# Clearing and loading the third score stack during the expert mixture, and clearing two rows by DMA

## The chip, the core and the metric

The kernel runs on one NeuronCore of a Trainium2 chip. The metric is the device time of one execution in microseconds (us), lower is better. The core has TensorE (PE, with its weight loads PEld), VectorE (DVE), ScalarE (ACT), GpSimd (POOL) and SyncE (SP), which issues most DMAs. The engines run side by side, each in its own program order, and meet at semaphores.

## The reference, cut to what matters

One transformer block on 1024 tokens of width 256. After a layer norm it adds two branches to the residual: causal attention with 16 heads of width 16, and a mixture of 8 experts with top-2 routing.

```python
xn = layernorm(x)                                   # [1024, 256]
# attention: per head h, with Qf, Kf scaled and partly swapped by w_std, w_rec
scores = Qf @ Kf.T / sqrt(16)                       # causal
attn   = softmax(scores) @ V  ->  @ W_proj.T
# mixture: cw[t, e] are the two kept router weights of a token, else 0
g, u = xn @ gate_w[e], xn @ up_w[e]                 # 8 experts, width 128
y    = sum_e cw[:, e] * ((silu(g) * u) @ down_w[e])
out  = x + attn + y
```

## The kernel before

The program has four stages: a **preparation** (norm, transposes, projections, router), the **mixture**, the **attention**, and a short end. Every stage is written out by hand for each engine; there is no scheduler.

**The mixture** (`MIXU`) has 16 units f = 0 to 15: expert e = f // 2, half of the tokens f % 2. PE does the gate product (line 1041), the up product (line 1041), and the down product of unit f - 2 (line 1053). ACT takes the tanh of the gate (line 604). DVE multiplies the gate (`mix_gate`, line 791) and the up part (`mix_up`, line 798). POOL multiplies by the router weight (line 468, "the weighting"), DVE rounds the product (`mix_high`, line 805), and POOL computes the rounding rest (line 473, "the rest"). In DVE's order `mix_high(f - 1)` stands in unit f, between `mix_gate(f)` with some maxima and `mix_up(f)`. Ahead of the weighting of an even unit POOL also splits the weights of the next expert (lines 451 and 452, "the split"). SP brings in the router weights of each unit, spread over all partitions (`spread_weight`, line 354); from f = 3 on it waits for the weighting of unit f - 3 first.

**Attention** works on 4 groups g of 4 heads, each in 12 units (`ATTU`). The operands of a group's scores lie in a pair of *stacks*, `qst[g % 3]` and `kst[g % 3]`: three pieces of 16 rows per head in rows 0 to 47 and 64 to 111, brought in by 12 DMAs (`load_stack`, lines 323 and 329). Rows 48, 49 and 112, 113 of `qst` take the negated row maxima later (`load_row`, line 345); the rows of `kst` beside them hold ones. All rows that no DMA fills must be zero in `qst`. Groups 0 and 3 share stack 0.

In attention unit i PE computes score tiles (line 1091), and between them the *row scores* (line 1019), whose maxima DVE takes for a later group (lines 817 and 822); then the product of the unit before with V (`values`, line 1108). ACT takes the exponential (line 622). On diagonal tiles POOL cuts the upper triangle away (`keep_causal`, line 483), two selects a unit; `values` waits for them. The row scores of a group are spread over the twelve units from the last three units of the group two before; those of group 0 and the first of group 1 stand in the mixture.

**The memory of the third stack.** `q_stack2` and `k_stack2` belong to the `late` allocation, which begins where the `early` one begins: over `wqk_raw`, `wvr_raw`, `warm`, `pj_raw`, `wT` and the first bytes of `eraw`. All engines that use `late` tiles first wait for the last down product (`late_free`, line 301). Then POOL clears `q_stack2` and sets `k_stack2` to ones (`clear_stack`, lines 400 and 401), ahead of the first `keep_causal`, and SP loads the stack (line 379). When group 1 begins, POOL clears the whole of `qst[0]` again (line 512), and SP loads group 3 behind that.

Of the kernel before, what the change touches and what calls it, by code (L numbers as in the profile page):

```python
# [23 lines left out]
P = 128  # L24
# [5 lines left out]
HALF = 512  # L30
# [97 lines left out]
    return hh % 2 * (GH // 2) + hh // 2  # L128


def thirds(items):
    items, n = list(items), len(items)
    return [items[n * k // 3:n * (k + 1) // 3] for k in range(3)]
# [44 lines left out]
def block_kernel(nc, x, small, w_qk, w_vr, w_pj, w_exp, out):  # L178
    with ExitStack() as ctx:
# [34 lines left out]
        with ExitStack() as early:  # L214
            def eb(name, shape, dt=F32):
                return sb(name, shape, dt, early)
            wqk_raw = eb("wqk_raw", [P, CC, 2 * C])
            wvr_raw = eb("wvr_raw", [P, CC, C + E])
            warm = eb("warm", [P, HALF], BF16)
            pj_raw = eb("pj_raw", [P, G, C])  # L220
            cwT = wqk_raw[0:E, :, :].rearrange("e k c -> e (k c)")
            wT = [eb(f"wT_{n}", [P, CC, 3 * C + E], F32R) for n in ("hi", "lo")]
            eraw = eb("eraw", [P, 4, 2 * C + C])
            egu = [[eb(f"gate_up_{n}{b}", [P, 2 * C], F32R) for n in ("hi", "lo")] for b in range(2)]
            edn = [[eb(f"down_{n}{b}", [P, C], F32R) for n in ("hi", "lo")] for b in range(3)]
            act_t = [eb(f"act_t{b}", [P, HALF]) for b in range(3)]
            act_s = [[eb(f"act_{n}{b}", [P, HALF], F32R) for n in ("hi", "lo")] for b in range(2)]
            cwb = [eb(f"cwb{b}", [P, HALF]) for b in range(3)]
# [74 lines left out]
        @block.sync  # L303
        def _(sp):
            for i in range(3):
                sp.dma_start(xs[:, 2 * i:2 * i + 2, :], x[:, 2 * i:2 * i + 2, :]).then_inc(x_in[i], 16)
            def load_experts(i):

                if i >= 2:
                    sp.wait_ge(ew_lo, 2 * (i - 1))  # L310
                sp.dma_start(eraw[:, 2 * i % 4:2 * i % 4 + 2, :], w_exp[:, 2 * i:2 * i + 2, :]).then_inc(exp_in[i], 16)

            sp.dma_start(wqk_raw[:, :, :], w_qk).then_inc(wqk_in, 16)
            load_experts(0)
            load_experts(1)
            sp.dma_start(pj_raw[:, :, :], w_pj).then_inc(wproj_in, 16)
            sp.wait_ge(prep_mm, LAST_X + 1)
            sp.dma_start(xs[:, :, :], x).then_inc(res_in, 16)

            def load_q(g, i, r):  # L320

                at, src = r * HEADROWS + i * HD, (2 * g + r) * HD
                sp.dma_start(qst[g % 3][at:at + HD, 2 * r:2 * r + 2, :].bitcast(F32),  # L323
                             qT[SPLIT3[i][0]][src:src + HD, :, :].bitcast(F32)).then_inc(stack_in[g], 16)

            def load_k(g, i, r):

                at, src = r * HEADROWS + i * HD, (2 * g + r) * HD
                sp.dma_start(kst[g % 3][at:at + HD, :, :].bitcast(F32),
                             kT[SPLIT3[i][1]][src:src + HD, :, :].bitcast(F32)).then_inc(stack_in[g], 16)  # L330

            def load_stack(g, parts=range(3)):

                for i in parts:
                    for r in range(2):
                        load_q(g, i, r)
                        load_k(g, i, r)

            def load_row(g):

                sp.wait_ge(max_used, (g + 1) * NMAX)
                for r in range(2):
                    for i in range(2):
                        at = r * HEADROWS + STK + i
                        sp.dma_start(qst[g % 3][at:at + 1, 2 * r:2 * r + 2, :].bitcast(F32),
                                     negm[g % 2][i][r * 2 * TT:(r + 1) * 2 * TT, :].bitcast(F32)).then_inc(row_in[g], 16)

            def spread_weight(f):

                e, hf = MIXU[f]  # L350
                if f >= 3:
                    sp.wait_ge(act_w, f - 2)
                src = cw_dram[e:e + 1, hf * HALF:(hf + 1) * HALF]
                sp.dma_start(cwb[f % 3][:, :], src.partition_broadcast(P)).then_inc(cwb_in[f % 3], 16)

            sp.wait_ge(stack_set, 2)
            sp.wait_ge(prep_lo, lows(unit[("qk", 1, 1)]))
            for i in range(3):
                for r in range(2):
                    load_q(0, i, r)  # L360
            sp.wait_ge(cw_out, 16)
            for f in range(3):
                spread_weight(f)
            sp.wait_ge(prep_lo, lows(unit[("qk", 3, 1)]))
            for i in range(3):
                for r in range(2):
                    load_k(0, i, r)
            for f in range(3, len(MIXU)):
                spread_weight(f)
                if f == 3:  # L370
                    load_experts(2)
                if 5 <= f < 8:
                    load_stack(1, [f - 5])
                if f == 8:
                    load_experts(3)
            load_row(0)
            late_free(sp)
            sp.wait_ge(stack_set, 3)
            load_stack(2)
            for g in range(1, G):  # L380
                load_row(g)
                if g + 2 < G:
                    sp.wait_ge(stack_set, 3 + g)
                    load_stack(g + 2)
            for i in range(3):
                sp.wait_ge(out_done, i + 1 + i // 2)
                sp.dma_start(out[:, 2 * i:2 * i + 2, :], xs[:, 2 * i:2 * i + 2, :]).then_inc(out_in, 16)
            sp.wait_ge(out_done, 6)
            sp.dma_start(out[:, 7:8, :], xs[:, 7:8, :]).then_inc(out_in, 16)
            sp.wait_ge(out_in, 5 * 16)  # L390

        @block.gpsimd
        def _(pool):
            def ones_stack(b):

                pool.memset(kst[b][:, :, :].bitcast(F32), 1.0).then_inc(stack_set, 1)

            def clear_stack(b):

                pool.memset(qst[b][:, :, :].bitcast(F32), 0.0)  # L400
                pool.memset(kst[b][:, :, :].bitcast(F32), 1.0).then_inc(stack_set, 1)


# [59 lines left out]
            for f, (e, hf) in enumerate(MIXU):  # L463
                if hf == 0 and 1 <= e < E - 1:
                    split_expert(e + 1)
                pool.wait_ge(cwb_in[f % 3], 16 * (f // 3 + 1))
                pool.wait_ge(up_used, f + 1)
                pool.tensor_tensor(act_t[f % 3][:, :], act_t[f % 3][:, :], cwb[f % 3][:, :],  # L468
                                   ALU.mult).then_inc(act_w, 1)
                if f == len(MIXU) - 1:  # L470
                    break
                pool.wait_ge(act_hi, f + 1)
                pool.tensor_tensor(act_s[f % 2][1][:, :], act_t[f % 3][:, :], act_s[f % 2][0][:, :],  # L473
                                   ALU.subtract).then_inc(act_lo, 1)
            late_free(pool)
            clear_stack(2)

            def keep_causal(n):

# [20 lines left out]
            def place_output(m):  # L500

                g, hf = m // 2, m % 2
                pool.wait_ge(o_step, 5 * m + 5)
                if m == 4:
                    pool.wait_ge(stack_in[3], 16 * STACK_DMAS)
                pool.tensor_copy(o_s[g][:, hf * HALF:(hf + 1) * HALF], onrm[m % 2][:, :]).then_inc(o_done, 1)

            for n in range(G * NATT):
                if n == NATT:
                    pool.wait_ge(st_mm, entries_before(NATT))  # L510
                    pool.wait_ge(stack_set, 3)
                    pool.memset(qst[0][:, :, :].bitcast(F32), 0.0).then_inc(stack_set, 1)
                    pool.wait_ge(stack_set, 4)
                if on_diagonal(n):
                    keep_causal(n)
                if n >= 3 and (n - 3) % NATT in HALF_ENDS and half_of(n - 3) < 2 * G - 2:
                    weigh_output(half_of(n - 3))
                if n >= 5 and (n - 5) % NATT in HALF_ENDS and half_of(n - 5) < 2 * G - 2:
                    place_output(half_of(n - 5))
# [440 lines left out]
        def _(pe):  # L960

            def keep_warm(n):

                for _ in range(n):
                    nc.tensor.matmul(bank[7][:, :], warm[:, 0:P], warm[:, :], start=True, stop=True)

            pe.wait_ge(warm_set, 1)
            keep_warm(20)
# [41 lines left out]
            def row_scores(g, i):  # L1010

                qt, k0, wc, w, piece, heads = MAXU[i]
                if i == 0:
                    pe.wait_ge(stack_in[g], 16 * STACK_DMAS)
                before = MAX_BANK[g * NMAX + i][1]
                if before >= 1:
                    pe.wait_ge(max_used, before)
# [181 lines left out]
```

## Time and profile before

| | us |
|---|---|
| median of 3 runs | 255.84 (255.04 to 256.8) |
| the profiled execution | 258.25 |
| its span, first to last instruction | 256.4 |
| mean granted TensorE clock | 0.978 of full speed |

In the span PE is busy for 238.0 us, DVE for 174.9, POOL for 125.9 and ACT for 115.9. The mixture ends and attention begins near 124 us. A time in the profile counts from the first instruction; "idle before" is time in which an engine stood still ahead of an instruction, with what released it. A granted clock of 1.00 is 2.4 GHz, one of 0.50 is 1.2 GHz.

### The profile page before, as it was taken

To read this page: it belongs to the slowest core of one execution; us is meant where nothing else is said; L and a number is where in the kernel's file an instruction comes from. 1 tells how busy PE (TensorE), PEld (TensorE's weight loads), DVE (VectorE), ACT (ScalarE), POOL (GpSimd) and SP (SyncE) were. 2 spreads that over 40 slices of the span, in tenths; PEclk is the share of its full clock that TensorE was granted. 3 is DMA by queue.
4 is the path that set the end of the run, shared out by engine and by line. 5 is a ranking of instruction groups with operands and counts; after the bars stand their busy time and mean duration, and the time that the engine had idled before them with its cause. 6 is when DMAs were issued, how large, how long until landed. Compare 5 with 4: busy or idle time off the path is not lost.

```text
span 256.4 us, 4016 instructions
## 1 busy us (share of the span) xinstructions
PE 238.0 (93%) x1359; PEld 158.2 (62%) x1359; DVE 174.9 (68%) x515; ACT 115.9 (45%) x235; POOL 125.9 (49%) x171
## 2 busy tenths in 40 slices
PE   8769999899999999999879999999999999999981
PEld 2349876688788888787536545555555453566541
DVE  2995765477777677885938998899988992116043
ACT  2147854220220302000326657676575678785830
POOL 8268962947585575744651623556104460263100
PEclk9989999999999999999958999999999999999999
DMA  6922049977931103100069100591000000001102
GB/s 200 403 75 106 0 79 227 255 144 125 175 154 42 57 27 82 45 1 3 1 98 133 17 4 1 82 144 26 5 3 0 0 0 9 0 0 51 33 4 83
DMA packets 6982, 18.55 MB, mean 72 GB/s; under 512 B 1704, under 2 KB 2216, under 8 KB 6064
## 3 DMA queue, kind: packets, MB, share of 16 engines
q1 hardware_dynamic: 6368, 17.57, 30.4%
q10 hardware_dynamic: 592, 0.71, 0.8%
q8 instruction: 11, 0.18, 0.3%
q14 instruction: 11, 0.09, 0.1%
HBM read 10.77 MB, written 1.08 MB: 46 GB/s over the span
## 4 chain that ended last, share of the span: by engine, by line
PE 54%; DVE 19%; POOL 7%; DMA 5%; ACT 5%; issue 4%; SPq 4%; DVEq 0%; ACTq 0%
PE banks L1108 12%; PE banks L1091 10%; PE banks L1041 10%; PE banks L1019 10%; DVE banks L822 6%; PE banks L1053 5%; DVE mx L817 4%; PE banks L1127 3%; DMA k_stack<-kT_hi 3%; DMA xs<-in_x 2%; ACT prob L622 2%; PE banks L1001 2%; SPq L323 2%; ACT act_t L604 1%; POOL q_stack L457 1%
## 5 line engine op out<-in xcount | busy, mean ns | idle before, releaser
L622 ACT ACTIVATE prob<-banks 128x512 f32<-128x512 f32 (+2 forms) x160 | 77.4, 558 | 43.9 <-PE banks L1091 43.6
L1019 PE MATMUL banks<-k_stack,q_stack 128*128 128x512 f32 (+3 forms) x192 | 63.2, 363 | 2.8 <-DMA k_stack<-kT_hi 1.0
L822 DVE CUSTOM_DVE_ANT_0 banks<-banks,mask_w 128x128 f32<-128x128 f32 (+3 forms) x128 | 59.5, 511 | 2.9 <-PE banks L1019 2.4
L1091 PE MATMUL banks<-q_stack,k_stack 128*128 128x512 f32 (+2 forms) x160 | 59.7, 411 | 0.2 <-DVE xs L868 0.2
L483 POOL TENSOR_SCALAR_AFFINE_SELECT prob<-prob 128x256 f32<-128x256 f32 x64 | 25.2, 406 | 56.5 <-ACT prob L622 55.9
L1091 PEld LDWEIGHTS banks<-q_stack,k_stack 128*128 128x128 f32 x160 | 29.1, 191 | 33.0 <-ACT prob L622 22.3
L817 DVE TENSOR_REDUCE mx<-banks 128x1 f32<-128x512 f32 x64 | 41.7, 683 | 7.2 <-PE banks L1019 7.0
L1108 PE MATMUL banks<-prob,v_aug 128*32 128x512 f32 (+3 forms) x384 | 42.0, 510 | 2.7 <-issue 1.8
L1019 PEld LDWEIGHTS banks<-k_stack,q_stack 128*128 128x128 f32 x192 | 35.4, 193 | 13.6 <-DVE mx L822 5.1
L473 POOL TENSOR_TENSOR act_lo<-act_t,act_hi 128x512 fp32r<-128x512 f32 x15 | 19.3, 1288 | 27.5 <-DVE act_hi L805 27.5
L604 ACT ACTIVATE act_t<-banks 128x512 f32<-128x512 f32 x16 | 9.6, 598 | 46.1 <-PE banks L1041 46.0
L1041 PE MATMUL banks<-xnT_hi,gate_up_hi 128*128 128x512 f32 x64 | 25.6, 401 | 0.3
L1041 PE MATMUL banks<-xnT_hi,gate_up_lo 128*128 128x512 f32 x64 | 25.2, 394 | 0.0
L1041 PE MATMUL banks<-xnT_lo,gate_up_hi 128*128 128x512 f32 x64 | 25.2, 394 | 0.0
L791 DVE SCALAR_TENSOR_TENSOR act_t<-act_t,banks 128x512 f32<-128x512 f32 x16 | 11.0, 687 | 19.3 <-ACT act_t L604 19.3
L468 POOL TENSOR_TENSOR act_t<-act_t,cwb 128x512 f32<-128x512 f32 x16 | 20.7, 1292 | 5.9 <-DMA cwb<-cw_scratch 5.9
L1053 PE MATMUL banks<-down_hi,act_hi 128*128 128x256 f32 x64 | 18.3, 285 | 0.7 <-POOL act_lo L473 0.4
L1053 PE MATMUL banks<-down_lo,act_hi 128*128 128x256 f32 x64 | 18.1, 283 | 0.0
L1053 PE MATMUL banks<-down_hi,act_lo 128*128 128x256 f32 x64 | 18.1, 282 | 0.0
L822 DVE DVE_READ_ACCUMULATOR2_ANT mx<- 128x1 f32 x128 | 17.8, 139 | 0.0
L1108 PEld LDWEIGHTS banks<-prob,v_aug 128*32 128x32 f32 x384 | 7.8, 109 | 15.5 <-issue 7.2
L887 DVE STREAM_TRANSPOSE oturn<-oraw 128x512 f32<-128x512 f32 x7 | 5.0, 712 | 13.6 <-ACT oraw L611 13.6
(152 smaller groups left out, 342.7 us busy)
## 6 DMA issues: line engine op xcount, KB each, us to landing
cwb<-cw_scratch SPq DMA_DIRECT2D x16, 256.0 KB, 3.6
eraw<-in_w_exp SPq DMA_DIRECT2D x4, 768.0 KB, 8.1
q_stack<-qT_hi SPq DMA_DIRECT2D x16, 128.0 KB, 4.5
k_stack<-kT_hi SPq DMA_DIRECT2D x16, 128.0 KB, 5.2
xs<-in_x SPq DMA_DIRECT2D x1, 1024.0 KB, 4.6
q_stack<-qT_lo SPq DMA_DIRECT2D x8, 128.0 KB, 5.2
k_stack<-kT_lo SPq DMA_DIRECT2D x8, 128.0 KB, 5.4
xs<-in_x SPq DMA_DIRECT2D x3, 256.0 KB, 4.9
```

The source lines that it names most:

```text
L468: pool.tensor_tensor(act_t[f % 3][:, :], act_t[f % 3][:, :], cwb[f % 3][:, :], ALU.mult).then_inc(act_w, 1)
L473: pool.tensor_tensor(act_s[f % 2][1][:, :], act_t[f % 3][:, :], act_s[f % 2][0][:, :], ALU.subtract).then_inc(act_lo, 1)
L483: pool.affine_select(out=part, in_=part, compare_op=ALU.is_ge, fill=0.0, base=0, pattern=[[0, 2], [1, P]], channel_multiplier=-1).then_inc ...
L604: nc.scalar.activation(act_t[f % 3][:, :], GATEB[:, :], ACT.Tanh, scale=0.5).then_inc(th_done, 1)
L622: nc.scalar.activation(prob[n % 3][:, heads[0]:heads[-1] + 1, 0:w], STB[s % 4][:, 0:len(heads) * w].rearrange("p (h q) -> p h q", h=len(he ...
L817: ins = nc.vector.tensor_reduce(mx[g % 2][:, piece, slot(heads[0]), qt:qt + 1], max_bank(g, i)[:, 0:w], AX, ALU.max)
L822: ins = nc.vector.tensor_tensor_reduce(src, src, mask_w[:, HALF - w:HALF], 1.0, MASKED, ALU.add, ALU.max, mx[g % 2][:, piece, slot(hh), qt ...
L1019: ins = nc.tensor.matmul(max_bank(g, i)[:, j * wc:(j + 1) * wc], qst[g % 3][:, slot(hh), qt * P:(qt + 1) * P], kst[g % 3][:, hh // 2, k0:k ...
L1041: ins = nc.tensor.matmul(b[:, :], egu[e % 2][a][:, at + c * P:at + (c + 1) * P], xnT[z][:, c, hf * HALF:(hf + 1) * HALF], start=(c == 0 an ...
L1053: ins = nc.tensor.matmul(MIXB[tt // 2][:, (tt % 2) * C:(tt % 2 + 1) * C], act_s[f % 2][a][:, t * P:(t + 1) * P], edn[e % 3][z][:, :], star ...
L1091: nc.tensor.matmul(STB[s % 4][:, 0:len(heads) * w].rearrange("p (h q) -> p h q", h=len(heads)), kst[g % 3][:, heads[0] // 2, kt * P:(kt + ...
L1108: ins = nc.tensor.matmul(PVB[hh * PAD:(hh + 1) * PAD, q0 - hf * HALF:HALF], vaug[:, kt, g * GH + hh, :], prob[n % 3][:, hh, 0:w], start=(k ...
```

## The change

The array `warm` grows by 832 bytes per partition, so that the first five early arrays fill exactly the memory of `q_stack2` and `k_stack2`, and no part of the expert buffers lies there. POOL clears `q_stack2` in four pieces, one behind the rest of each of the units 3 to 6, and sets `k_stack2` to ones behind that of unit 7. SP waits for this after it has issued the router weights of unit 8, and loads the stack in three parts of four DMAs, behind the router weights of units 9, 10 and 11. The clearing between mixture and attention is gone. For group 3, two DMAs copy two zero rows of the other half of stack 0 over the rows of the old maxima, ahead of the 12 loads; the clearing of the whole of `qst[0]` on POOL is gone.

```diff
-            warm = eb("warm", [P, HALF], BF16)
+            warm = eb("warm", [P, HALF + 416], BF16)
...
+            def clear_rows(g):
+                for r in range(2):
+                    at, clear = r * HEADROWS + STK, (1 - r) * HEADROWS + STK
+                    sp.dma_start(qst[g % 3][at:at + 2, 2 * r:2 * r + 2, :].bitcast(F32),
+                                 qst[g % 3][clear:clear + 2, 2 * r:2 * r + 2, :].bitcast(F32)).then_inc(stack_in[g], 16)
...
                 if f == 8:
                     load_experts(3)
+                    sp.wait_ge(stack_set, 3)
+                if 9 <= f < 12:
+                    load_stack(2, [f - 9])
             load_row(0)
-            late_free(sp)
-            sp.wait_ge(stack_set, 3)
-            load_stack(2)
             for g in range(1, G):
                 load_row(g)
                 if g + 2 < G:
-                    sp.wait_ge(stack_set, 3 + g)
+                    sp.wait_ge(st_mm, entries_before(g * NATT))
+                    clear_rows(g + 2)
                     load_stack(g + 2)
...
+                if f == 3:
+                    pool.wait_ge(prep_mm, len(PREP))
+                    pool.wait_ge(pj_lo, 2)
+                    pool.wait_ge(cw_out, 16)
+                if 3 <= f < 7:
+                    pool.memset(qst[2][:, f - 3, :].bitcast(F32), 0.0)
+                if f == 7:
+                    ones_stack(2)
             late_free(pool)
-            clear_stack(2)
...
             for n in range(G * NATT):
-                if n == NATT:
-                    pool.wait_ge(st_mm, entries_before(NATT))
-                    pool.wait_ge(stack_set, 3)
-                    pool.memset(qst[0][:, :, :].bitcast(F32), 0.0).then_inc(stack_set, 1)
-                    pool.wait_ge(stack_set, 4)
...
-                    nc.tensor.matmul(bank[7][:, :], warm[:, 0:P], warm[:, :], start=True, stop=True)
+                    nc.tensor.matmul(bank[7][:, :], warm[:, 0:P], warm[:, 0:HALF], start=True, stop=True)
```

The waits of PE and POOL on `stack_in[3]` count the two further DMAs.

## Rows read from the trace of the kernel before

**Rows 1.** The page, part 2: granted TensorE clock in 40 equal slices

```profile
PEclk9989999999999999999958999999999999999999
```

**Rows 2.** Stretches: length, busy us (and instructions) of PE, PEld, DVE, ACT, POOL; PEclk, DMA

```profile
124.09:159.22 35.13, 32.66 (x177) 17.39 (x177) 28.10 (x89) 20.25 (x41) 14.68 (x23) 0.90 0.33 46
159.22:190.49 31.27, 30.61 (x189) 16.56 (x185) 28.03 (x90) 20.30 (x42) 13.22 (x25) 1.00 0.38 53
130.04:137.66 7.62, 7.62 (x39) 3.92 (x39) 3.56 (x12) 2.98 (x6) 1.84 (x5) 0.60 0.97 138
163.59:168.48 4.89, 4.89 (x38) 2.64 (x39) 4.53 (x13) 3.13 (x8) 3.18 (x7) 1.00 0.96 144
```

**Rows 3.** The chain that ended last, in order: start us, us, what

```profile
28.70 3.58 POOL q_stack L457 x4
32.28 1.76 POOL k_stack L396
...
65.07 0.50 PE banks L1019
...
162.84 0.61 ACT oraw L611
```

**Rows 4.** Timeline, all engines, at the mixture's end: start us, us, what, idle before

```profile
123.96 3.52 POOL L400 MEMSET q_stack<- 128x4096 f32 x1 [3.01 <-PE banks L1053]
...
124.66 2.16 ACT L622 ACTIVATE prob<-banks 128x512 f32<-128x512 f32 x4 [7.98 <-PE banks L1091]
...
129.18 1.48 POOL L483 TENSOR_SCALAR_AFFINE_SELECT prob<-prob 128x256 f32<-128x256 f32 x4
...
130.04 1.93 PE L1108 MATMUL banks<-prob,v_aug 128*32 128x512 f32 x8 [1.83 <-issue]
```

**Rows 5.** Stretches around falls of the granted clock, columns as in rows 2

```profile
126.00:128.20 2.20, 1.80 (x8) 1.00 (x7) 2.20 (x10) 1.20 (x3) 2.20 (x2) 1.00 0.00 0
...
129.30:136.10 6.80, 6.06 (x25) 3.10 (x26) 2.00 (x4) 1.58 (x3) 2.17 (x6) 0.50 0.85 119
...
16.85:20.06 3.21, 3.21 (x13) 2.67 (x12) 3.14 (x7) 1.66 (x5) 3.05 (x6) 0.50 0.63 219
8.30:9.80 1.50, 0.03 (x1) 0.06 (x1) 1.36 (x7) 0.00 (x0) 0.00 (x0) 1.00 1.02 427
```

**Rows 6.** Timeline of POOL in the mixture

```profile
61.65 1.29 POOL L468 TENSOR_TENSOR act_t<-act_t,cwb 128x512 f32<-128x512 f32 x1
...
72.52 1.29 POOL L468 TENSOR_TENSOR act_t<-act_t,cwb 128x512 f32<-128x512 f32 x1
...
80.04 1.28 POOL L473 TENSOR_TENSOR act_lo<-act_t,act_hi 128x512 fp32r<-128x512 f32 x1 [2.88 <-DVE act_hi L805]
...
83.22 1.29 POOL L468 TENSOR_TENSOR act_t<-act_t,cwb 128x512 f32<-128x512 f32 x1
...
86.91 1.29 POOL L468 TENSOR_TENSOR act_t<-act_t,cwb 128x512 f32<-128x512 f32 x1
```

**Rows 7.** Timeline of DVE in the mixture

```profile
63.33 0.42 DVE L805 CAST act_hi<-act_t 128x512 fp32r<-128x512 f32 x1
...
74.12 0.42 DVE L805 CAST act_hi<-act_t 128x512 fp32r<-128x512 f32 x1
...
85.17 0.42 DVE L805 CAST act_hi<-act_t 128x512 fp32r<-128x512 f32 x1
...
88.88 0.69 DVE L791 SCALAR_TENSOR_TENSOR act_t<-act_t,banks 128x512 f32<-128x512 f32 x1 [1.33 <-ACT act_t L604]
89.96 0.42 DVE L805 CAST act_hi<-act_t 128x512 fp32r<-128x512 f32 x1
```

**Rows 8.** Line 354 (spread of the router weights): time from issue to landing

```profile
DMA to landing us min/median/max: 3.0/3.6/7.1
```

**Rows 9.** Timeline of POOL where group 1 begins

```profile
158.13 3.53 POOL L512 MEMSET q_stack<- 128x4096 f32 x1 [8.53 <-PE banks L1091]
```

**Rows 10.** Timeline of SP's queue: first load of group 3

```profile
161.68 0.53 SPq L323 DMA_DIRECT2D q_stack<-qT_hi  x1
```

More of the change, by code:

```diff
@@ L128, in slot, with stack_dmas @@
     return hh % 2 * (GH // 2) + hh // 2
+def stack_dmas(g):
+    return STACK_DMAS + (2 if g >= 3 else 0)
 def thirds(items):
@@ L394, in ones_stack @@
             def ones_stack(b):
-                pool.memset(kst[b][:, :, :].bitcast(F32), 1.0).then_inc(stack_set, 1)
-            def clear_stack(b):
-                pool.memset(qst[b][:, :, :].bitcast(F32), 0.0)
                 pool.memset(kst[b][:, :, :].bitcast(F32), 1.0).then_inc(stack_set, 1)
@@ L504, in place_output @@
                 if m == 4:
-                    pool.wait_ge(stack_in[3], 16 * STACK_DMAS)
+                    pool.wait_ge(stack_in[3], 16 * stack_dmas(3))
                 pool.tensor_copy(o_s[g][:, hf * HALF:(hf + 1) * HALF], onrm[m % 2][:, :]).then_inc(o_done, 1)
             for n in range(G * NATT):
-                if n == NATT:
-                    pool.wait_ge(st_mm, entries_before(NATT))
-                    pool.wait_ge(stack_set, 3)
-                    pool.memset(qst[0][:, :, :].bitcast(F32), 0.0).then_inc(stack_set, 1)
-                    pool.wait_ge(stack_set, 4)
                 if on_diagonal(n):
@@ L1013, in row_scores @@
                 if i == 0:
-                    pe.wait_ge(stack_in[g], 16 * STACK_DMAS)
+                    pe.wait_ge(stack_in[g], 16 * stack_dmas(g))
                 before = MAX_BANK[g * NMAX + i][1]
```

## The prediction

> **What bounds the kernel now.** I read three views. The granted clock in slices first [rows 1]: two places are below full speed, the end of the loading and the slices where the mixture ends. Then the stretch view, which sets like beside like [rows 2]: group 0 of attention, from its first score tile at 124.09 to that of group 1 at 159.22, takes 35.13 us; group 1, the same twelve units, takes 31.27 us. Group 0 even has less to do (one normalisation fewer, eleven V products instead of twelve) and is 3.86 us longer. Of the excess, the piece from the first V product to the first tile of unit 4 shows most: 7.62 us at clock 0.60 against 4.89 us at 1.00 for the same units of group 1.
>
> The timeline says why [rows 4]. Unit 0 is on the diagonal, so its V product waits for two selects on POOL. POOL stands first in the clearing of stack 2, from 123.96 until the selects begin at 129.18. The exponentials that the selects need were ready at 126.82 (124.66 + 2.16). PE therefore stood still for 1.83 us before 130.04. Then the clock fell: at 0.50, the 1.2 GHz level, from 129.30 to 136.10 [rows 5].
>
> The rest is shared between engines. In the mixture PE is nearly always busy, yet the chain passes from DVE's maxima to the row score at 65.07 [rows 3], so a late DVE makes PE late. In attention DVE is busy 28.03 of 31.27 us in group 1. POOL has room on average, but in program order, and that is where the change pays.
>
> **Part 1: the clearing leaves the transition.** Without 5.2 us of clearing, POOL is free when the second pair of exponentials ends at 126.82. Two selects run in the four-select row of 1.48 us, so 0.4 us behind the last pair is enough: ready at 127.25, earlier than PE's last tile before the stop, which ends at 130.04 - 1.83 = 128.21. What is late next is PE's own queue, and the whole idle time goes: **-1.83 us**.
>
> **Part 2: the clock.** I take the fall to follow from that stop. Without it the stretch after the first V product runs as in group 1: 7.62 - 4.89 = **-2.73 us**. The bound from the other side is 0, the fall coming anyway (a rival below).
>
> **Part 3: what the rest of group 0 gives back.** From unit 4 to its end group 0 takes 159.22 - 137.66 = 21.56 us, group 1 takes 190.49 - 168.48 = 22.01 us. In the slow stretch DVE was idle over half the time (3.56 of 7.62 us busy); when that idle time is gone, DVE may hold group 0 back as it does group 1. Between 0 and +0.45; I take **+0.25**, the middle, since group 1's extra normalisation accounts for some. Group 0 would last 35.13 - 4.31 = 30.8 us, with DVE at 28.10 of it, 91%; group 1 runs at 90%, so that is possible but leaves nothing further.
>
> **Part 4: the clearing enters the mixture.** Four clears of 1024 columns took 3.58 us, 0.90 each; the ones took 1.76 [rows 3]. Each runs behind the rest of its unit and delays the weighting of the next. The delay matters only if the rounding on DVE, which follows that weighting, gets late. So I compare the end of a weighting (POOL) with the start of its rounding (DVE) [rows 6, 7]:
> - Behind units 4 and 6 the next weighting is an odd unit's, with no split ahead; there POOL waits nearly 3 us for DVE, as in the 2.88 us before the rest of unit 7. This hides 0.90 each; were that cover gone, each would cost 0.90.
> - Unit 3: the weighting of unit 4 ends at 61.65 + 1.29 = 62.94, its rounding starts at 63.33: room 0.39. A clear of 0.90 delays DVE by 0.5. That is the place where the chain runs from DVE to PE at 65.07 [rows 3], so I count it whole.
> - Unit 5: 72.52 + 1.29 = 73.81 against 74.12, room 0.31: DVE 0.6 late. The maximum behind it frees a score bank that PE takes at once; whole again.
> - Unit 7: 83.22 + 1.29 = 84.51 against 85.17, room 0.66: the ones make DVE 1.1 late. But DVE waits 1.33 us for the tanh soon after, at 88.88, and in between PE's row scores use a bank freed before. I count nothing; at most 1.1.
>
> Sum **+1.1 us**, bounds 0 and +2.2. A gain is excluded: POOL only gets more to do here, and the 12 loads add SP issues.
>
> **Part 5: SP's queue.** Behind the router weights of unit 8, SP now waits for the ones. Queued behind that wait are the weights of units 9 to 15, the 12 loads and the row loads; POOL's weighting waits for the weights. The ones are done at 80.04 + 1.28 + 1.76 and the 1.1 of delay, 84.2. Unit 9's weights then take a median 3.6 us to land [rows 8]: 87.8. Their weighting began at 86.91 before; with the PE delay of 1.1 and POOL's own lateness it is due near 89.1, and its rounding (89.96 before) leaves room until 89.8. So **0**, with 2.0 us in hand. Units 10 and 11 have four issues ahead of them, about 0.6 each, but POOL reaches unit 10 only behind a split and a further unit. SP was far ahead before; it is now nearly in step.
>
> **Part 6: no price.** The clearing of stack 0 at 158.13 to 161.66 held only selects [rows 9]; the V product behind them waited for ACT to empty the output bank, which ran at 162.84 to 163.45 [rows 3]. Removing it gives 0. The loads of group 3 left at 161.68, behind this clearing [rows 10]; they now can leave when the last scores of group 0 are done, about 158.1 (what released the clearing), and two more issues of about 0.6 us fit in the 3.5 us. If their landing were late, group 1's last three units would wait; nothing points to it. The larger `warm` lengthens one clear ahead of the first input's landing: 0.
>
> **The sum.** -1.83 - 2.73 + 0.25 + 1.1 = -3.2 us. The span of 256.4 becomes 253.2; with the 1.85 us around it (258.25 - 256.4) the profiled execution would read 255.0. The median of the three runs stands 2.41 below the profiled execution; I carry the -3.2 over and get 255.84 - 3.2 = **252.6 us**. Ends of this case: -4.6 (no cost in parts 3 and 4) gives 251.3; -1.83 - 2.73 + 0.45 + 2.2 = -1.9 gives 253.9.
>
> **Rival A: the clock falls anyway.** From 126.00 to 128.20 PE is not dense either: it waits for DVE, which adds the mixture to the residual, and these waits stay. A stop of 1.5 us at 8.30 passed without a fall, so a gap alone doesn't decide [rows 5]. Then only parts 1, 3 and 4 count: -1.83 + 0.25 + 1.1 = -0.5, 255.3 us. If the fall is as short as the one at 16.85, 3.21 us and so half of that lost, 1.6 of the 2.73 is kept as loss: -1.6, 254.2. The Trainium skill ("TensorE: Matmul & The Clock Gate", Part 1) says that a monitor sets the clock by how busy the array has been recently; by that rule the thin stretch before the stop counts with it, and this rival would be the outcome if the thin stretch were enough. For the forecast speaks that the clock was still 1.00 in 126.00 to 128.20 and fell only inside the stop. **Chance 0.18.**
>
> **Rival B, slower: the router weights arrive late.** The mechanism is part 5. Landing took up to 7.1 us in this execution [rows 8]. If the loads of stack 2 and the weights share the DMA queues so that this becomes the rule for units 9, 10 and 11, unit 9's weights land at 91.3 instead of the 89.8 that is free: 1.5 us, and as much for each of the two units behind, since each has four stack loads ahead of it. 4.6 us on the mixture: -3.2 + 4.6 = +1.4, 257.2 us. It decides from a landing of 5.6 us on. Against it: the loads of stack 1 lay between weight spreads in the same way without a wait of POOL, though those spreads were issued further ahead. **Chance 0.07.**
>
> **Chances.** The forecast has 0.72; 0.03 stay for what I don't see. The bound of 1% that a measurement of this kernel can tell is 2.56 us, below 253.3: four fifths of the forecast's case, and none of the rivals, so faster 0.60. Slower by over 1% would need more than rival B: 0.03. Within 1%: 0.37. The range takes the forecast's case and most of rival A: 251.2 to 255.3.
>
> **What the changed profile would show.** The V product of unit 0 starts without idle time, some 4 us after the first score tile instead of 5.95 (130.04 - 124.09). The granted clock stays at 1.00 there. From first tile to first tile, group 0 lasts about 30.8 us. The mixture ends about 1.1 us later, with DVE waiting for POOL ahead of the roundings of units 4, 6 and 8 by about 0.5, 0.6 and 1.1 us, and POOL never waiting for a weight spread. The prediction is wrong if the clock still falls, if POOL waits for the spread of unit 9, or if the mixture grows by over 2.2 us.

## The result, and the profile after

The changed kernel takes 254.73 us (median of 16 runs, 253.91 to 255.57), the kernel before 256.55 in as many runs beside it. The ratio is 0.9935 with an interval of 0.9913 to 0.9957: 1.7 us less, between 1.1 and 2.2. The direction was right; the size was not: 3.2 us had been forecast. The measured 0.65% falls into the case "within 1%", which had been given a chance of 0.37, and not into "faster" by over 1%, which had 0.60. Ratios and counts leave out executions that lie over 1.5% above the fastest of their kernel: 3 of 82 of the kernel before, all with a mean granted clock of 0.979 or less.

The two profiled executions differ by more, 258.25 against 255.57 (spans 256.4 and 253.8). Where do the 2.6 us come from? First the transition. The page's granted clock in 40 slices, kernel after; the dip of [rows 1] at the mixture's end is gone, one near the start remains:

```profile
PEclk9988999999999999999999999999999999999998
```

Group 0, group 1, and from the first V product to the first tile of unit 4, kernel after, columns as in [rows 2]:

```profile
126.11:156.58 30.47, 29.84 (x177) 16.09 (x177) 27.83 (x89) 20.01 (x41) 8.64 (x20) 1.00 0.01 2
156.58:187.80 31.22, 30.56 (x189) 16.54 (x185) 27.98 (x90) 20.29 (x42) 10.84 (x24) 1.00 0.38 54
130.15:135.03 4.88, 4.88 (x39) 2.64 (x38) 4.08 (x15) 3.10 (x7) 1.99 (x5) 1.00 0.00 0
```

Group 0 lasts 30.47 us instead of the 35.13 of [rows 2], 4.66 less; its slow piece takes 4.88 us instead of 7.62. The V product follows its predecessor without a stop; timeline of PE, kernel after, the row that answers to the last of [rows 4]:

```profile
130.15 1.06 PE L1118 MATMUL banks<-prob,v_aug 128*32 128x512 f32 x8
```

But group 0 begins at 126.11 instead of 124.09. Measured from the first gate product of unit 0 (37.12 before, 37.21 after), the mixture is 1.9 us longer. POOL's timeline of the kernel after, which answers to [rows 6], shows the clears in its order, and two waits for a DMA which were not there before:

```profile
59.68 0.95 POOL L488 MEMSET q_stack<- 128x1024 f32 x1
...
62.54 1.30 POOL L476 TENSOR_TENSOR act_t<-act_t,cwb 128x512 f32<-128x512 f32 x1
...
73.97 1.29 POOL L476 TENSOR_TENSOR act_t<-act_t,cwb 128x512 f32<-128x512 f32 x1
...
82.46 1.81 POOL L409 MEMSET k_stack<- 128x2048 f32 x1
...
86.17 1.30 POOL L476 TENSOR_TENSOR act_t<-act_t,cwb 128x512 f32<-128x512 f32 x1
...
95.30 1.29 POOL L476 TENSOR_TENSOR act_t<-act_t,cwb 128x512 f32<-128x512 f32 x1 [0.49 <-DMA cwb<-cw_scratch]
...
101.46 1.29 POOL L476 TENSOR_TENSOR act_t<-act_t,cwb 128x512 f32<-128x512 f32 x1 [2.72 <-DMA cwb<-cw_scratch]
```

DVE, kernel after, at the roundings of units 4, 6, 8 and 11, the first three as in [rows 7]; now it stands still ahead of each, for POOL (the row at 89.99 is the gate product that waits for the tanh):

```profile
63.88 0.43 DVE L815 CAST act_hi<-act_t 128x512 fp32r<-128x512 f32 x1 [0.40 <-POOL act_t L476]
...
75.29 0.43 DVE L815 CAST act_hi<-act_t 128x512 fp32r<-128x512 f32 x1 [0.50 <-POOL act_t L476]
...
87.50 0.43 DVE L815 CAST act_hi<-act_t 128x512 fp32r<-128x512 f32 x1 [1.08 <-POOL act_t L476]
...
89.99 0.69 DVE L801 SCALAR_TENSOR_TENSOR act_t<-act_t,banks 128x512 f32<-128x512 f32 x1 [0.27 <-ACT act_t L614]
...
102.78 0.43 DVE L815 CAST act_hi<-act_t 128x512 fp32r<-128x512 f32 x1 [0.82 <-POOL act_t L476]
```

The 1.08 is followed by a wait of only 0.27 for the tanh, where 1.33 stood before: that delay was swallowed. The chain of the kernel after (start, us, what) says where the 0.82 comes from. It runs from the ones through SP's queue behind them and a DMA of nearly 10 us to POOL and DVE:

```profile
82.46 1.82 POOL k_stack L409
84.30 0.32 SPq L366
...
87.77 0.58 SPq L366
...
90.32 1.33 SPq L334
91.70 9.69 DMA cwb<-cw_scratch
...
101.46 1.30 POOL act_t L476
...
103.12 0.68 DVE act_t L808
```

The start of the rest on POOL, unit by unit and relative to the first gate product, dates each loss: it comes later than before by 0.47 from unit 4 on, by 1.1 from unit 6, by 2.25 in unit 8 but 1.0 again in unit 9, by 1.9 from unit 11 to the end. From the first tile of group 1 to the end all is as before: 97.22 us against 97.18.

### The profile page after: what moved, and what is told of

It reads as the page before. It is cut to its first block, busy times and chain, and to the rows that moved or that the text cites. A ratio compares the mean times of both kernels' runs of the same rounds, so it can differ in the third digit from the quotient of the medians.

```text
span 253.8 us, 4020 instructions
## 1 busy us (share of the span) xinstructions
PE 235.5 (93%) x1359; PEld 157.0 (62%) x1359; DVE 174.7 (69%) x515; ACT 115.6 (46%) x235; POOL 122.8 (48%) x173
## 3 DMA queue, kind: packets, MB, share of 16 engines
HBM read 10.77 MB, written 1.08 MB: 47 GB/s over the span
## 4 chain that ended last, share of the span: by engine, by line
PE 40%; DVE 20%; POOL 16%; DMA 7%; issue 7%; SPq 5%; ACT 4%; DVEq 0%; ACTq 0%; POOLq 0%
PE banks L1118 12%; PE banks L1101 10%; PE banks L1029 7%; DMA cwb<-cw_scratch 5%; DVE banks L832 5%; DVE mx L827 5%; POOL act_t L476 4%; PE banks L1051 3%; PE banks L1137 3%; SPq L328 3%; POOL gate_up_lo L459 2%; PE banks L1011 2%; ACT prob L632 2%; DMA xs<-in_x 2%; POOL act_lo L481 2%
## 5 line engine op out<-in xcount | busy, mean ns | idle before, releaser
L1101 PE MATMUL banks<-q_stack,k_stack 128*128 128x512 f32 (+2 forms) x160 | 58.7, 405 | 0.2 <-DVE xs L878 0.2
L1029 PEld LDWEIGHTS banks<-k_stack,q_stack 128*128 128x128 f32 x192 | 34.5, 188 | 15.6 <-DVE mx L832 7.5
L1118 PE MATMUL banks<-prob,v_aug 128*32 128x512 f32 (+3 forms) x384 | 40.9, 497 | 0.9 <-ACT prob L632 0.5
```

The lines of the kernel that those rows point to most:

```text
L1029: ins = nc.tensor.matmul(max_bank(g, i)[:, j * wc:(j + 1) * wc], qst[g % 3][:, slot(hh), qt * P:(qt + 1) * P], kst[g % 3][:, hh // 2, k0:k ...
L1101: nc.tensor.matmul(STB[s % 4][:, 0:len(heads) * w].rearrange("p (h q) -> p h q", h=len(heads)), kst[g % 3][:, heads[0] // 2, kt * P:(kt + ...
L1118: ins = nc.tensor.matmul(PVB[hh * PAD:(hh + 1) * PAD, q0 - hf * HALF:HALF], vaug[:, kt, g * GH + hh, :], prob[n % 3][:, hh, 0:w], start=(k ...
```

## The experiments

Ten runs. Besides its time, each has one profile, cut here at the same three places: **mixture** (first gate product to first score tile), **to unit 4** (from there to the first tile of unit 4) and **rest** of group 0. The remainder of a span, ahead of the mixture and behind group 0, differs by up to 1.4 us between the twelve profiles, mostly with a fall of the clock near the start. Eight profiles show that fall, all five of the kernel before and its variants among them; whether the change has a hand in it stays open.

| kernel | us | ratio to before (interval) | mixture | to unit 4 | rest |
|---|---|---|---|---|---|
| before, first profile | | | 86.97 | 13.57 | 21.56 |
| before, second profile | 256.73 | 1.001 (0.997 to 1.005) | 86.82 | 10.86 | 21.57 |
| after | 254.73 | 0.9935 (0.991 to 0.996) | 88.90 | 8.92 | 21.55 |
| after, second profile | 254.72 | 0.9932 (0.990 to 0.996) | 88.75 | 8.93 | 21.56 |
| loads after the row load | 254.57 | 0.9924 (0.990 to 0.995) | 88.28 | 8.93 | 21.56 |
| loads three units later | 254.54 | 0.9919 (0.989 to 0.995) | 87.96 | 8.93 | 21.56 |
| ones in the gap | 254.68 | 0.9926 (0.990 to 0.996) | 88.35 | 8.94 | 21.54 |
| all clears in the gap | 253.15 | 0.9877 (0.983 to 0.992) | 87.11 | 8.95 | 21.54 |
| clears in the gap, loads late | 253.29 | 0.9874 (0.983 to 0.992) | 87.03 | 8.93 | 21.54 |
| before, stop filled | 255.43 | 0.9948 (0.992 to 0.998) | 86.96 | 10.86 | 21.57 |
| before, longer stop | 259.06 | 1.0102 (1.006 to 1.014) | 86.86 | 14.39 | 21.55 |
| group 3's part alone | 256.02 | 1.0004 (0.996 to 1.005) | 87.03 | 12.32 | 21.57 |

**The kernel before, again.** 

> The kernel before, unchanged, so that each of its executions shows its granted clock. Theory A (the fall of the clock at the mixture's end is the term that was sized from one unlucky execution): the executions lie from 255 to 258 us, the mean granted clock goes from about 0.99 in the short ones to 0.978 in the long ones, and the median execution loses 1.5 to 2 us to that fall instead of 2.73. Theory B (the fall is the same in every execution): clocks within 0.003 of each other, and the spread comes from elsewhere. Ratio 1.000 under both.

Theory A holds in kind; its size, 1.5 to 2 us for the median execution, comes out smaller below. The first lines are the stretch of the stop and the one after it in this second profile, the second the V product of its PE timeline:

```profile
127.90:129.50 1.60, 0.00 (x0) 0.00 (x0) 0.71 (x3) 0.24 (x1) 1.60 (x4) 1.00 0.00 0
129.50:136.10 6.60, 6.54 (x45) 4.02 (x46) 4.77 (x14) 3.80 (x9) 2.30 (x6) 1.00 0.96 137
```

```profile
129.56 1.06 PE L1108 MATMUL banks<-prob,v_aug 128*32 128x512 f32 x8 [1.83 <-issue]
```

The stop is the same to the hundredth, 1.83 us, and the clock stays at 1.00; the V product takes 1.06 us instead of 1.93, and the piece to unit 4 is 2.71 us shorter than in the first profile. So the same stop costs 2.7 us in one execution and nothing in another. Over 79 executions of the kernel before, 34 had a mean granted clock up to 0.982 and took 257.2 us on average; the 45 others 255.9. The profiled execution that the forecast was read from, at 0.978, is of the first kind. The mean clock counts these falls only roughly, as it does not say where in the kernel a fall lay: the profiled execution of "group 3's part alone" had one at this place and a mean of 0.984.

**The stop filled.** 

> The kernel before, with 14 matmuls of 256 columns on PE in front of the first V product, which do nothing but fill the stop of 1.83 us; POOL's clearing and the wait for it stay. They write the V product's own bank, which the V product then starts anew. Theory A (the stop brings the clock down, but only in part of the executions, about 16 of 35, with 2.7 us each): no execution below a mean granted clock of 0.983, gain 1.2 us (0.46 x 2.7) in the median. Theory B (as forecast, every execution loses 2.7 us): gain 2.7. Theory C (the thin stretch ahead of the stop brings it down): executions at 0.978 remain, gain 0.

```diff
+                if n == 0:
+                    pe.wait_ge(mix_done, len(MIXB))
+                    for _ in range(14):
+                        nc.tensor.matmul(PVB[:, 0:2 * P], identf[:, :].bitcast(BF16)[:, 0:P], identf[:, :].bitcast(BF16),
+                                         start=True, stop=True)
```

Timeline of PE, stop filled: the fillers and the V product, which waits as long as ever for POOL.

```profile
128.33 1.70 PE L1102 MATMUL banks<-identf 128*128 128x256 bf16 x14
130.32 1.06 PE L1113 MATMUL banks<-prob,v_aug 128*32 128x512 f32 x8 [0.29 <-issue]
```

The gain is 1.3 us (0.5 to 2.2), at equal waiting: this is what the clock's fall costs on average. It is theory A's 1.2 and half of the forecast's 2.73. The thin stretch ahead of the stop is still there, and theory C's gain of 0 lies outside the interval. One of the twelve executions still had 0.980, at 255.77 us; its profile was not taken, so whether the clock fell here or elsewhere stays open.

**The stop lengthened.** 

> The kernel before with one more POOL clear of 1.8 us (into memory that nothing uses) ahead of the clearing of stack 2, so that PE's stop lasts 3.6 us instead of 1.83. Theory A (the longer PE stands still, the surer the clock falls): nearly every execution at or below a mean clock of 0.982, loss of 1.8 + 0.54 x 2.7 = 3.3 us. Theory B (whether the clock falls doesn't depend on the length of the stop): the same share of executions as before, loss 1.8.

```diff
+            spare = lb("spare", [P, 2048])
...
             late_free(pool)
+            pool.memset(spare[:, :], 1.0)
             clear_stack(2)
```

```profile
131.69 1.94 PE L1110 MATMUL banks<-prob,v_aug 128*32 128x512 f32 x8 [3.59 <-issue]
```

The row (PE timeline, stop lengthened) shows a stop of 3.59 us. The loss is 2.6 us (1.5 to 3.7), between the two theories' 3.3 and 1.8, and 5 of 6 executions lie at 0.979 or below, against 27 of 79 of the kernel before. The share speaks for A, the time leaves B possible. In this profile V product to unit 4 takes 6.68 us, 1.8 more than the 4.89 of [rows 2]. The fall was as long as the 6.80 us of [rows 5], but 2.8 us of it passed while PE stood still anyway (stretches of this profile, inside the stop and behind it):

```profile
128.80:131.60 2.80, 0.00 (x0) 0.00 (x0) 0.18 (x1) 0.00 (x0) 2.80 (x5) 0.50 0.00 0
131.70:135.60 3.90, 3.90 (x13) 1.68 (x13) 0.69 (x1) 0.95 (x2) 1.02 (x3) 0.50 0.98 134
```

So what a fall costs here hangs on how much of it meets work: A's 3.3 had reckoned with 2.7 us for each.

**Loads after the row load.** 

> The changed kernel, but SP loads the third stack after the first row load, at 108 us, instead of between the router weights of units 9 to 12. Theory A (the late router weights of unit 11 cost 0.9 us of the mixture): mixture shorter by 0.9 than in the changed kernel, group 0 of attention starts near 125.2 instead of 126.1, POOL waits for no router weights after unit 0, gain against before 2.6 us instead of 1.7. Theory B (the DMA wait is covered by something else that is as late): same time as the changed kernel, gain 1.7.

```diff
                 if f == 8:
                     load_experts(3)
-                    sp.wait_ge(stack_set, 3)
-                if 9 <= f < 12:
-                    load_stack(2, [f - 9])
             load_row(0)
+            sp.wait_ge(stack_set, 3)
+            load_stack(2)
```

POOL waits for no router weights but those of unit 0. From the rest of unit 3 to that of unit 11 it loses 1.1 us against before, where the changed kernel loses 2.0. So this stretch is shorter by the 0.9 that theory A said; the whole mixture is shorter by 0.6, as units 0 to 3 of this profile were 0.3 later already. In the medians, 0.16 us apart and taken on different occasions, theory A's 0.9 can't be seen.

**All clears in the gap**, with the loads as in the changed kernel. 

> The changed kernel, with the clears put where POOL waits for DVE's rounding anyway: two pieces in unit 3 and two in unit 5, the ones in unit 7, each between the weighting and the rest; the loads stay behind the router weights of units 9 to 11. Theory A (clears behind the rest of an odd unit delay the next weighting by 0.5, 0.6 and, through SP, unit 11 by 0.9): group 0 starts within 0.3 us of the kernel before (124.1), gain 3.7 us. Theory B (the mixture's growth comes from the loads' DMA traffic itself): group 0 starts at 125 to 126, gain 1.7 to 2.6.

```diff
+                if f in (3, 5):
+                    for k in (f - 3, f - 2):
+                        pool.memset(qst[2][:, k, :].bitcast(F32), 0.0)
+                if f == 7:
+                    ones_stack(2)
                 pool.wait_ge(act_hi, f + 1)
```

Timeline of POOL, units 3, 5 and 7: a clear, then the rest, which still waits for DVE.

```profile
54.40 1.84 POOL L486 MEMSET q_stack<- 128x1024 f32 x2
57.87 1.29 POOL L490 TENSOR_TENSOR act_lo<-act_t,act_hi 128x512 fp32r<-128x512 f32 x1 [1.63 <-DVE act_hi L816]
...
65.73 1.84 POOL L486 MEMSET q_stack<- 128x1024 f32 x2
68.75 1.29 POOL L490 TENSOR_TENSOR act_lo<-act_t,act_hi 128x512 fp32r<-128x512 f32 x1 [1.17 <-DVE act_hi L816]
...
76.50 1.81 POOL L409 MEMSET k_stack<- 128x2048 f32 x1
79.44 1.29 POOL L490 TENSOR_TENSOR act_lo<-act_t,act_hi 128x512 fp32r<-128x512 f32 x1 [1.13 <-DVE act_hi L816]
```

The pieces of code that stood behind the rest are gone. The same work costs the mixture 0.2 us instead of 1.9, and the gain is 3.15 us (1.9 to 4.4), with theory A's 3.7 inside the interval. More than 1 us of wait is left ahead of each rest, so this is real room. The 12 loads lie in the mixture as before and make no router weights late, as SP starts them 6 us earlier (78.34 instead of 84.30): the traffic alone is not the cause.

**Clears in the gap, loads late.** 

> Both together: clears in POOL's waits of units 3, 5 and 7, loads after the first row load. Theory A: as the clears in the gap alone, gain 3.7 us, group 0 at 124.1, no wait for router weights; it is the fastest of the four or equal to the clears in the gap. Theory B (loads near the transition cost what they saved in the mixture): slower than the clears in the gap alone by up to 0.9 us.

Both edits together gain 3.2 us. With the clears in the gap no difference from the place of the loads can be seen. These two versions are faster than both kernels: 10 of their 12 executions lie below the fastest of the 28 of the changed kernel, 253.85 us.

**The ones alone in the gap.** 

> The changed kernel with the ones alone moved, between the weighting and the rest of unit 7, where POOL waits for DVE; the four clears stay behind the rests of units 3 to 6 and the loads behind the router weights of units 9 to 11. Theory A (the late router weights of unit 11 come from SP waiting for late ones; the clears cost 0.55 and 0.6): mixture 1.1 to 1.3 us longer than before instead of 2.0, no wait of POOL for router weights after unit 0, gain 0.7 to 0.9 us more than the changed kernel. Theory B (the 12 loads among the router weights make them late whenever SP starts): POOL still waits in unit 11, mixture 2.0 longer.

The edit is the last two added lines above. There is no wait in unit 11. The mixture takes 88.35 us, 1.4 above before, of which 1.2 came between units 3 and 6, from the clears that stayed. The profile bears theory A out; the time does not, as the gain of 1.9 us (1.2 to 2.7) is not distinguishable from the changed kernel's.

**The changed kernel again, and its loads three units later.** 

> The changed kernel unchanged, a second time, beside the next one on the same chip. Theory A (the wait for unit 11's router weights is there in every execution): POOL waits for them again by 2 to 3 us, the mixture from first gate product to first score tile takes about 88.9 us again. Theory B (it was an accident of one execution): no wait, 88.0 us. Ratio to before 0.9935 under both.

> The changed kernel, with SP's wait for the ones and the three parts of the loads moved from units 8 to 11 to units 12 to 14, behind the router weights that they had delayed. Clears on POOL as in the changed kernel. Theory A (late router weights cost 0.9 us, by SP's order and not by the bytes): no wait of POOL in unit 11, mixture 88.0 to 88.2 us, 0.6 to 0.9 us faster than the changed kernel beside it. Theory B (the loads make whatever weights are in flight late): a wait moves to unit 13 or 14, no gain.

```diff
                 if f == 8:
                     load_experts(3)
+                if f == 12:
                     sp.wait_ge(stack_set, 3)
-                if 9 <= f < 12:
-                    load_stack(2, [f - 9])
+                if 12 <= f < 15:
+                    load_stack(2, [f - 12])
```

POOL's weighting of unit 11, in the changed kernel's second profile and in the one with later loads:

```profile
100.66 1.30 POOL L476 TENSOR_TENSOR act_t<-act_t,cwb 128x512 f32<-128x512 f32 x1 [2.63 <-DMA cwb<-cw_scratch]
```

```profile
98.60 1.29 POOL L477 TENSOR_TENSOR act_t<-act_t,cwb 128x512 f32<-128x512 f32 x1
```

The wait is no accident, and it is SP's order: with the same 12 loads three units later nothing waits, and the mixture is 0.8 us shorter. The two medians, 254.72 and 254.54, don't resolve it. The three versions without this wait have mixtures 0.6 us shorter than the changed kernel on average, but their 31 executions are only 0.24 us faster on average than its 28 (from 0.53 faster to 0.02 slower, an estimate across occasions). So the wait is shown, and its 0.9 us in the profiles; the times bear out less of it, and why stays open.

**Group 3's part alone.** 

> Only the part for group 3 on the kernel before: two zero rows by DMA, no second clearing of stack 0 on POOL. Forecast and theory A: 0 (within 0.5 us); POOL's select at the start of group 1 is earlier, the V product behind it is not. Theory B (POOL's selects held the V product of group 1): gain 0.5 to 1.

There is no difference, as forecast, though with an interval of 1 us either side. Its profile holds a third size of the fall: to unit 4 it takes 12.32 us, 1.5 more than without a fall. Its V product starts at 129.13 after a stop of 1.84 us; the clock is still at 1.00 then, falls 1.2 us later, and for half as long as in [rows 5]:

```profile
127.20:130.30 3.10, 1.26 (x10) 0.36 (x10) 0.98 (x5) 0.38 (x1) 2.55 (x5) 1.00 0.36 42
130.40:133.60 3.20, 3.20 (x15) 1.87 (x15) 1.98 (x3) 1.19 (x2) 0.82 (x2) 0.50 0.89 136
```

## Why the prediction was wrong, point by point

**Part 1 was right.** -1.83 had been forecast for the wait. The piece to unit 4 without any fall is 10.86 us before and 8.92 after: -1.9.

**Part 2 is the term that was mis-sized, in the sum's last step.** The stop does bring the clock down: with the stop filled, 11 of 12 executions have a mean clock of 0.988 or more, and none of the 71 of the changed kernel and its variants, which have no stop, lies below 0.982, while 27 of 79 of the kernel before lie at 0.979 or less. But -2.73 is what one execution lost; three profiles of kernels with this stop lost 2.7, 1.5 and nothing. On average it is 1.3 us (0.5 to 2.2). "I carry the -3.2 over" to the median was the failed step. A hint was on the table: the profiled execution lay 2.41 us above the median, above all three runs, and the text treated this as an offset. The Trainium skill ("TensorE: Matmul & The Clock Gate", Part 1) says that the monitor does not start with the kernel, so that the point where the clock changes varies from run to run. The profiles agree in that the fall came 0.7 us ahead of the V product, 1.2 us behind its start, or not at all, each time after the same stop of 1.83 or 1.84 us. Rival A had the fall coming in the changed kernel too; that did not happen in either of its profiles. That the measured -1.7 lies beside rival A's -1.6 is chance: there half of the fall's loss stayed, in the changed kernel's profiles the whole fall is gone.

**Part 3 was 0 instead of +0.25.** The rest of group 0 takes 21.55 us in every profile, and DVE, busy for 27.83 of 30.47 us, still did not hold it back.

**Part 4 was right in each item.** Forecast: DVE late by 0.5, 0.6 and 1.1, the first two whole, the third hidden behind the wait for the tanh. Measured: idle of 0.40, 0.50 and 1.08; the mixture behind by 0.5, then 1.1, and no more after unit 8.

**Part 5 was wrong, and it had the mechanism at hand as rival B.** Zero was forecast, with 2.0 us in hand for unit 9. Unit 9's weights were indeed in time. But unit 11's, issued at 91.70 behind eight loads, landed 9.7 us later. The working used a median landing of 3.6 us [rows 8] which held while SP was far ahead and its queue thin; the kernel after has, for the same line:

```profile
DMA to landing us min/median/max: 3.4/5.2/10.4
```

and in the stretch of that landing the DMA engines have no idle share left (last but one number):

```profile
91.70:101.40 9.70, 9.70 (x56) 8.38 (x55) 6.92 (x16) 2.14 (x4) 5.69 (x5) 1.00 1.05 135
```

The Trainium skill ("DMA: Bandwidth & Descriptors", Queues, rings and completion order) says that each DMA engine takes the descriptors of a ring in order. By that rule a transfer issued behind eight others stands behind their descriptors, which fits the 9.7 us here; with the loads issued later, nothing waited. In the profiles the price was 0.9 us, not rival B's 4.6 (three times its 1.5 would be 4.5): room ahead of DVE's rounding hid most of the 2.72 that POOL waited, and units 9 and 10 cost nothing.

**Part 6 was right**, as far as 1 us can tell.

With the measured terms the sum reads -1.9 (wait) - 1.3 (clock, average) + 1.1 (clears) + 0.9 (router weights) = -1.2 us; measured is -1.7 (-1.1 to -2.2). With the 0.2 that the times bear out for the router weights it would be -1.9. For the clears in the gap, -1.9 - 1.3 + 0.2 = -3.0 against -3.15. So 1.5 us were forecast and did not come. The clock term, sized from one execution, is 1.4 too large by itself; the router weights took up to 0.9 more, and parts 1 and 3, 0.3 better than forecast, gave some of it back.

## What to carry to other kernels

Work that is moved to an engine with idle time must go where that engine waits, not merely where it has time: here the same clears cost the mixture 1.7 us less when they stood ahead of a wait instead of behind it, some 0.9 of it (in the profiles) because SP no longer waited so long for the ones. A wait added to a queue that was far ahead also spends the lead of everything behind it; price the landings in the crowded queue that it makes. And before a term that hangs on the clock is carried from a profile to the median, look at whether that execution is a typical one.

## What the runs showed of the hardware

In one execution a stop of TensorE of 1.83 us, behind some 2 us of thinner work, came with 6.8 us at 1.2 GHz that began inside the stop. In another execution of the same program it came with none. In a third, of a kernel with the same stop, 3.4 us at 1.2 GHz began 1.2 us after the stop's end. A stop of 3.59 us came with a mean clock of 0.979 or less in 5 of 6 executions, against 27 of 79 with the shorter stop. 14 idle matmuls in the stop recovered 1.3 us (0.5 to 2.2) without anything else being done earlier.
